# Writing the padding rows of a routed token table beside the chunk tables instead of after them

**Profile.** One profiled execution on the slowest core, in us unless ns is written; L12 is line 12 of the kernel. 1 busy time (PEld: TensorE's weight loads), 2 busy tenths in 40 slices (PEclk: granted clock), 3 DMA queues, 4 the chain that ended last, 5 costly groups with the idle time before them and its releaser, 6 DMA issues.

```text
span 1671.8 us, 44572 instructions
## 1 busy us (share of the span) xinstructions
PE 1589.0 (95%) x11915; PEld 1313.4 (79%) x11916; DVE 1239.2 (74%) x3472; ACT 1042.2 (62%) x2606; POOL 820.1 (49%) x1935
## 2 busy tenths in 40 slices
PE   7999972999999999999999999999999999999698
PEld 6888851788888888888888888888888887888576
DVE  5999863677777777777777777777777777777587
ACT  3888770666666666666666666666666666666354
POOL 1477773454544445454444545444454544545333
PEclk9999985999999999999999999999999999999899
DMA  5477744111111111111111111111111111111287
GB/s 167 144 248 251 256 155 163 33 48 38 47 38 44 42 38 47 38 47 38 44 41 38 47 38 47 38 45 41 38 47 38 47 38 38 47 38 48 85 277 254
DMA packets 63771, 136.03 MB, mean 81 GB/s; under 512 B 9744, under 2 KB 13456, under 8 KB 63728
## 3 DMA queue, kind: packets, MB, share of 16 engines
q1 hardware_dynamic: 42400, 75.61, 15.7%
q0 software_dynamic: 16720, 51.53, 8.0%
q10 hardware_dynamic: 4608, 8.39, 1.3%
HBM read 71.36 MB, written 64.13 MB: 81 GB/s over the span
## 4 chain that ended last, share of the span: by engine, by line
PE 88%; DVE 3%; issue 3%; DMA 2%; POOL 2%; SPq 1%; ACT 1%; DVEq 0%; ACTq 0%; POOLq 0%
PE ps L792 14%; PE ps L519 14%; PE ps L743 8%; PE ps L762 6%; PE ps L783 6%; PE ps L727 5%; PE ps L780 5%; PE ps L718 5%; PE ps L759 4%; PE ps L769 4%; PE ps L735 3%; PE ps L771 3%; PE ps L614 2%; PE ps L633 1%; PE ps L819 1%
## 5 line engine op out<-in xcount | busy, mean ns | idle before, releaser
L792 PE MATMUL ps<-W,XT 128*128 x540 | 263.2, 610 | 1.0 <-ACT XT L952 0.9
L447 POOL TENSOR_TENSOR FAC<-EF 128x2 f32<-128x2 f32 x135 | 26.8, 199 | 407.0 <-ACT EF L960 407.0
L471 POOL DMA_INDIRECT exp_d<-OV,IDO x135 | 147.6, 1093 | 107.9 <-issue 95.1
L946 ACT ACTIVATE SG<-LS 128x256 f32<-128x256 f32 x135 | 56.3, 417 | 201.2 <-DVE LS L1380 201.2
L1363 DVE SCALAR_TENSOR_TENSOR ST<-SP_,CONT,ps 64x256 f32<-64x256 f32 x270 | 129.6, 480 | 53.7 <-PE ps L718 48.6
L743 PE MATMUL ps<-W,XT 128*128 x540 | 153.3, 407 | 0.0
L783 PE MATMUL ps<-KV,TM 128*128 128x64 f32 x1080 | 150.9, 262 | 0.0
L762 PE MATMUL ps<-SIN,AM 128*128 128x64 f32 x1080 | 150.3, 262 | 0.0
L974 ACT ACTIVATE SP_<-ST,FAC 128x256 f32<-128x256 f32 x270 | 122.5, 500 | 37.3 <-PE ps L783 37.1
L792 PEld LDWEIGHTS ps<-W,XT 128*128 128x128 f32 x540 | 92.8, 192 | 66.5 <-issue 66.5
L783 PEld LDWEIGHTS ps<-KV,TM 128*128 128x128 f32 x1080 | 142.9, 193 | 0.0
(11 more groups left out here) (237 smaller groups left out, 4508.1 us busy)
## 6 DMA issues: line engine op xcount, KB each, us to landing
X<-rows_d SPq DMA_DIRECT2D x135, 258.0 KB, 2.6
W<-exp_d SPq DMA_DIRECT2D x64, 256.0 KB, 4.1
X<-in_x SPq DMA_DIRECT2D x32, 256.0 KB, 5.0
out<-W ACTq DMA_DIRECT2D x32, 256.0 KB, 4.6
W<-in_wfkvT SPq DMA_DIRECT2D x8, 768.0 KB, 6.5
rows_d<-PADR SPq DMA_DIRECT2D x16, 258.0 KB, 5.0
CTX<-in_ctxT SPq DMA_DIRECT2D x16, 154.0 KB, 2.6
exp_d<-OV,IDO POOLq DMA_INDIRECT x135, 2.7
```

Source lines behind the costliest of these rows:

```text
L471: g.indirect_dma_start(exp_d, bass.IndirectOffsetOnAxis(ap=IDO[:, w, :], axis=0), OV[:, w, :], None).then_inc(S[f"d_o{w}"], 16)
L792: last = mm(ps[:, 6, :], XT[:, w, k, :], W[:, k, bass.ds(e * (3 * D), 2 * D)], start=(k == 0), stop=(k == KT - 1))
```

**Starting point.**

| | before |
|---|---|
| median of 3 runs | 1673.88 us (1673.01 to 1674.93) |
| the profiled execution's own time | 1673.87 us |
| span of the profile | 1671.8 us |
| TensorE busy | 1589.0 us (95%) |
| VectorE busy | 1239.2 us (74%) |
| ScalarE busy | 1042.2 us (62%) |
| GpSimd busy | 820.1 us (49%) |

**Reference program.**

```python
x = x + xattn(ctx, ctx, layernorm(x), ...)
h = rms_norm(layernorm(x), norm_w)
scores = softmax(einsum('bsd,ed->bse', h, Wg))
rw, sel = top_k(scores, 2)
combined = batch_idx * E + sel.reshape(-1)
sorted_indices = argsort(combined)
x_sorted = xr[sorted_indices]                  # rows grouped by (batch, expert)
...
o = gsa_chunk(q, k, v, slot, g)                # chunked scan over each expert's rows
...
out = (restored * rw[..., None, None]).sum(2).reshape(b, s, HIDDEN)
x = x + einsum('bsd,od->bso', rms_norm(out, gnorm_w), Wo)
```

**Change tried.** The copy of the row ends to `PDI` becomes the first step of the table work, and it raises `tables` to 1; the last step of the tables raises it to 2. SyncE still waits for 1 before it writes the padding rows, which it now does while the tables are worked out; it then waits for 2 and reads the first row number. Its waits for the padding rows and for the end of routing now stand after that read, ahead of the first row load. GpSimd and TensorE wait for `tables` at 2. In `phase_a_over` the 43 waits of `PAIR_ENDS` become one, on `d21`; those on `base` and on the scatters stay.

```diff
-PAIR_ENDS = (("attn_ps", 2), ("bn1", 2), ("bn2", 2), ("cbcn", 1), ...
...
         def phase_a_over(eng):
 
-            for name, count in PAIR_ENDS:
-                eng.wait_ge(S[name], count * NG)
+            eng.wait_ge(S["d21"], NG)
             eng.wait_ge(S["base"], 1)
             for u in range(3):
                 eng.wait_ge(S[f"d_scat{u}"], 128 * len(range(u, NG, 3)))
...
             for e in range(E):
                 r = sp.value_load(PDI[0:1, e:e + 1], min_val=0, max_val=PADROW)
                 sp.dma_start(rows_d[bass.ds(r, P), :], PADR[:, :]).then_inc(S["d_padw"], 16)
-            sp.wait_ge(S["d_pad"], 16 * E)
-            sp.wait_ge(S["d_padw"], 16 * E)
-            phase_a_over(sp)
+            sp.wait_ge(S["tables"], 2)
...
                 r = sp.value_load(RTI[0:1, bass.ds(c, 1)], min_val=0, max_val=PADROW + (E - 1) * P)
+                if isinstance(c, int) and c == 0:
+                    sp.wait_ge(S["d_pad"], 16 * E)
+                    sp.wait_ge(S["d_padw"], 16 * E)
+                    phase_a_over(sp)
                 wait(sp, S["xT_ps"], nu)
...
             phase_a_over(g)
-            g.wait_ge(S["tables"], 1)
+            g.wait_ge(S["tables"], 2)
...
-            pe.wait_ge(S["tables"], 1)
+            pe.wait_ge(S["tables"], 2)
...
             dve.wait_ge(S["slot"], 3 * NG)
+            V.tensor_copy(PDI[:, :], ps[:, 3, 0:E]).then_inc(S["tables"], 1)
             step(V.tensor_tensor(PDF[:, :], ps[:, 3, 0:E], eoff[:, :], ALU.subtract))
             settle()
             step(V.tensor_scalar(CNTI[:, :], PDF[:, :], float(P - 1), None, ALU.add))
-            step(V.tensor_copy(PDI[:, :], ps[:, 3, 0:E]))
```

More of the change, by code:

```diff
@@ L69, in ahead @@
     return min(count, 2 * NG) if isinstance(count, int) else count
[L72 to L77, removed]
 def xattn_gsa_moe(nc, x, ctxT, wk, wq, wv, woT, bqc, bvc, bo, nwc, wqgT, wfkvT, gwc, fwoT, out):
```

**Effect.** The kernel needs nearly the same time, 0.38% less.

With the change the kernel takes 1667.57 us (median of 6 runs, 1665.98 to 1668.73), against 1673.75 us before (6 runs, 1672.49 to 1675.13): 6.2 us less. The ratio is 0.9962, with a 95% interval of 0.9950 to 0.9975. The profiled execution after took 1668.30 us, with a span of 1666.3 us.

The account below looks back on a forecast made before the run. The prediction took the gap between routing and chunk loop, with TensorE nearly idle, to count almost one for one: 7.4 us saved less 0.6 for contention gives 6.8 us less, so 1667.1 us, range 1665.3 to 1670.0.

Parts of the forecast that it names:

- the 10 us: Between routing and chunk loop: pad writes start when PDI is known, about 10.1 us sooner; not all to be had.
- at most 7.4: First row load, held by the row scatters, goes at about 274.9 us instead of 282.32, saving at most 7.4 us.
- Contention: Pads and scatters share DMA engines filled by some 390 GB/s; 0.6 us of the gain is lost.
- half of the excess: Some 55 GB/s too much over 8.5 us, 1.2 us if scatters carry it all; half of that taken.
- landed at about 271.5 us: Pad writes, issued by about 269 us, land by about 271.5 us and are off the path.
- the sum: Gap before the chunk loop: 7.4 us saved minus 0.6 us contention, 6.8 us less.
- TensorE's start: Start of chunk loop: states ready at 276.27 us, before the row lands at 277.5; close, but not later.
- The dropped waits: Waits removed on other engines end early and are worth nothing.
- The slower outcome: Pads and scatters halve each other's pace; 15.7 us of scatters become 31, time about 1682 us; chance of slower 0.03.

**Why the prediction was right.**

The forecast was 1667.1 us, in a range of 1665.3 to 1670.0, and faster; measured were 1667.57 us.

**Main cause.** Before, the eight padding writes were issued one after another behind the finished tables, in a gap in which TensorE stood idle, and their landing at 281.5 us was the last thing that the chunk loop's first row load waited for. The change issues them about 10 us sooner, beside the table work, so they land at 275.0 us; the load then waits for the row scatters at 275.4 instead. The early writes alone, with all waits left and the row number read last, gave 0.9966 of the time before (0.9953 to 0.9978), as against 0.9962 for the whole change; the change without them gave 0.9999 (0.9989 to 1.0009); and holding the writes back until the scatters had landed cost 0.25% (0.16% to 0.35%).

**The scatters cap the gain.** The prediction did not book the 10 us by which the writes start sooner, but at most 7.4: VectorE clears the loop's states with a memset that waits for the scatters, and before the change it began at 274.7 us. That was the step that made it right: counted from the matmul that gives the row ends, the first load goes 16.87 us later instead of 23.84, 6.97 us sooner, for 6.8 predicted.

**Contention was booked at 0.6 us and took about 0.9.** The prediction took the DMA engines to be full at some 390 GB/s, set the scatters' 202 GB/s and the padding rows' 243 against that, and had the scatters carry half of the excess, which by its sum was 1.2 us in all. (A write is 264,192 bytes, so the eight add 249 GB/s and the excess comes to 1.3 us; this changes little.) With both streams in flight, from 262 to 274 us, the engines were busy for 0.96 of the time at 356 GB/s. The last scatter landed 4.21 us after its issue instead of 3.33. The direction and the bound were right for this pair of traces; that half would be carried by the scatters was a guess. The Trainium skill (DMA: Bandwidth & Descriptors, "Queues, rings and completion order") says that each DMA engine serves in turn, packet by packet, the queues for which it has work; by that rule neither stream goes ahead of the other, and the trace agrees in so far as both landed later.

**The padding rows came off the path with little to spare.** The prediction had them landed at about 271.5 us, over 3 us ahead of the scatters. They landed at 275.03 us, 0.33 us ahead of the last scatter: the eight writes took 10.06 us to issue instead of 8.49, and the last landed 4.45 us after its issue instead of 2.52. Neither was in the sum. That it cost nothing is in part luck, since the prediction had not worked out what contention does to the padding rows, and they used up nearly all of their slack.

**The scatters had landed sooner than read.** The memset from which the prediction read their landing began at 274.67 us, but their semaphore was complete at 274.11 already; VectorE needed half a microsecond for its last waits and the start of the memset. This makes up for the larger contention and for the load, which goes 0.34 us after the landing where 0.2 was booked, so the errors of the sum almost cancel. On GpSimd the last scatter's row of the timeline ends earlier still, at 272.12 us in the trace after, against a landing at 275.36. The Trainium skill (Perfetto Trace Analysis, "DMA Instruction — SWDGE (GPSIMD)") says that such a row ends when the last descriptor is written and not when the data have moved; the trace agrees, with 3.24 us between the two.

**TensorE came out slightly late, where it was said not to.** The prediction saw that the states would be ready only just ahead of the first row, and left TensorE's start to the row. The states were ready at 277.38 us, and TensorE then had to read the first chunk's expert number into a register, which the sum had left out (kernel after; ns min/median/max, then first and last start us of that line):

```profile
L665 PEldq TENSOR_LOAD <-ETI x135: 296/302/493, 277.7 to 1533.7; - x135
...
L665 PEldq MOVE  x72: 29/37/43, 278.6 to 1534.4; - x72
```

It was done at 278.65; the row had landed at 278.40, and the transposes began at 278.71. Before, they began 0.04 us after the landing, so this costs some 0.3 us of the 6.97; the row itself took 0.1 us longer to land, which leaves 6.60 at the first transpose.

**The dropped waits were rightly worth nothing.** On every engine the waits on long finished counters run while the engine would stand anyway: before the change they are through at 260.9 us on TensorE and at 271.4 on VectorE, and both then stand until the scatters have landed at 274.1. On SyncE they take 1.3 us and are through 0.75 us ahead of the landing that ends the stage. Reading the first row number ahead is worth 0.5 to 0.6 us, as the trace shows (from the landing to the load 0.34 us with it, 0.92 without it and with the early writes), too little for the timed runs to tell apart.

**The slower outcome did not come about.** It had padding rows and scatters halve each other's pace, for 1682 us; from 262 to 274 us the two streams ran at 356 GB/s together, against 202 for the scatters alone before, and the scatters' landing moved by about 0.9 us.

**What to carry to other kernels.**

Writes that many engines' next stage waits for should start when their addresses are known, not when the last table of the stage is done; what that is worth is the distance to the next thing that the stage waits for, and not the distance by which the writes move. Work out for both streams what running side by side costs: here the early writes kept 0.33 us of some 3 us of slack. Waits on counters that are long complete cost time only where they stand behind the event that comes last: look at when the last of them passes and at what the one after it waits for. Where the stage ahead ends some microseconds sooner or later from one execution to the next, count from a mark at its end before you compare two traces.

**What the runs showed of the hardware that was not expected.**

Most of SyncE's reads of a row number into a register are slower while the scatters run. With the padding rows beside the scatters (first row, kernel after) and with all scatters landed (second row, padding rows held back), in ns min/median/max of eight:

```profile
L287 SPq TENSOR_LOAD <-PDI x8: 268/550/859, 259.6 to 269.3; - x8
```

```profile
L298 SPq TENSOR_LOAD <-PDI x8: 263/268/476, 271.8 to 279.8; - x8
```

The median doubles from 268 to 550 ns, and the eight writes, each of which follows such a read, take 10.06 us to issue instead of 7.99. It is not so for every read: one of the eight beside the scatters took 268 ns, and the first one with all scatters landed 476. Padding rows in flight alone don't do it, since in the kernel before the last four reads, beside padding rows but after the scatters, took 267 to 273 ns. What the reads share with the scatters, the runs don't show.

The matmul that ends the routing stage came between 255.03 and 258.83 us in the six traces, 3.8 us apart, though all kernels are the same ahead of it but for the order in which SyncE's, VectorE's and other programs go on afterwards. This spread is more than half of the whole gain; its cause was not looked into.
